# First group's weighing, square, scaling and first u block in halves; W2's mean ahead of group 1's sums

**Profiler page.** One profiled execution on the slowest core, in us unless ns is written; L12 is line 12 of the kernel. 1 busy time (PEld: TensorE's weight loads), 2 busy tenths in 40 slices (PEclk: granted clock), 3 DMA queues, 4 the chain that ended last, 5 costly groups with the idle time before them and its releaser, 6 DMA issues. The chain is left out here.

```text
span 539.1 us, 14048 instructions
## 1 busy us (share of the span) xinstructions
PE 526.5 (98%) x4126; PEld 491.5 (91%) x4126; DVE 441.6 (82%) x1051; ACT 441.2 (82%) x816; POOL 442.6 (82%) x487
## 2 busy tenths in 40 slices
PE   8999999999999999999999999999999999999992
PEld 7799999999999999999999999999999999999982
DVE  4777889878789887888978888988888978878887
ACT  4868898888899888898888888988888988887751
POOL 4688988888888888988889888888988888888553
PEclk9999999999999999999999999999999999999998
DMA  8144344334324334424423434413434423333112
GB/s 249 59 83 116 97 101 117 77 81 114 108 86 117 82 80 111 116 78 117 88 73 112 117 78 117 110 53 110 117 78 117 108 66 99 97 71 89 40 39 79
DMA packets 60777, 51.86 MB, mean 96 GB/s; under 512 B 6484, under 2 KB 56408, under 8 KB 60760
## 3 DMA queue, kind: packets, MB, share of 16 engines
q1 hardware_dynamic: 60760, 51.65, 36.4%
HBM read 34.80 MB, written 16.84 MB: 96 GB/s over the span
## 5 line engine op out<-in xcount | busy, mean ns | idle before, releaser
L1120 PE MATMUL ps_v<-w_hi,h_hi 128*128 128x258 f32 x512 | 134.9, 285 | 1.0 <-DVE w_lo L892 1.0
L1120 PE MATMUL ps_v<-w_lo,h_hi 128*128 128x256 f32 x512 | 132.4, 282 | 0.0
L533 ACT ACTIVATE h_sb<-hid,b_col 128x512 f32<-128x512 f32 x128 | 87.4, 683 | 47.4 <-PE hid L1087 47.3
L424 POOL TENSOR_TENSOR sq_pair<-h_sq 128x512 f32<-128x512 f32 x63 | 97.7, 1570 | 32.6 <-ACT h_sq L546 32.6
L1120 PE MATMUL ps_v<-w_hi,h_lo 128*128 128x258 f32 x512 | 104.9, 287 | 0.2 <-DVE h_lo L754 0.2
L1087 PE MATMUL hid<-u_hi,w_hi 128*128 128x512 f32 x256 | 102.9, 402 | 0.0
L1087 PE MATMUL hid<-u_hi,w_lo 128*128 128x512 f32 x256 | 99.8, 390 | 0.0
L1120 PEld LDWEIGHTS ps_v<-w_hi,h_hi 128*128 128x128 f32 x512 | 97.5, 190 | 1.2 <-DVE w_lo L892 1.2
L1120 PEld LDWEIGHTS ps_v<-w_lo,h_hi 128*128 128x128 f32 x512 | 96.3, 188 | 0.0
L602 ACT ACTIVATE out_sb<-z_sb,z_shift,z_rstd 128x256 f32<-128x256 f32 x120 | 62.5, 590 | 35.8 <-DVE z_shift L819 35.8
L754 DVE TENSOR_TENSOR h_lo<-h_sb,h_hi 128x1024 fp32r<-128x1024 f32 x64 | 86.2, 1347 | 3.6 <-ACT h_hi L541 3.0
(11 more groups left out here) (142 smaller groups left out, 1120.7 us busy)
## 6 DMA issues: line engine op xcount, KB each, us to landing
x_sb<-in_x SPq DMA_DIRECT2D x32, 512.0 KB, 6.1
out<-out_sb SPq DMA_DIRECT2D x30, 512.0 KB, 2.9
adj_sb<-in_adj SPq DMA_DIRECT2D x32, 256.0 KB, 5.9
d_inv_all<-d_inv_rows SPq DMA_DIRECT2D x30, 256.0 KB, 5.2
w_rows<-in_L_gnn_W SPq DMA_DIRECT2D x2, 512.0 KB, 5.6
out<-out_sb SPq DMA_DIRECT2D x3, 256.0 KB, 2.1
d_inv_rows<-d_inv SPq DMA_DIRECT2D x30, 2.0 KB, 1.4
gamma_all<-in_L_gnn_gamma SPq DMA_DIRECT2D x1, 256.0 KB, 7.0
```

Source lines behind the costliest of these rows:

```text
L424: nc.gpsimd.tensor_tensor(sq_pair[:, i], h_sq[:, 2 * i], h_sq[:, 2 * i + 1], ALU.add).then_inc(pair_ready, 1)
L533: nc.scalar.activation(h_sb[:, hb], ps_hid[hb % 2][:, :], ACT.Relu, bias=b1_col[:, hb:hb + 1]).then_inc(h_ready, 1)
L1120: last = nc.tensor.matmul(ps_v[:, b, 0:n], h[:, hb, nodes_b], w[:, hb, 0:n], start=(piece == 0 and i == 0), stop=(piece == 2 and i == 1))
```

**Timings so far.**

| | before |
|---|---|
| median of 3 runs | 541.19 us (541.16 to 541.85) |
| profiled execution, its own time | 540.91 us |
| span of the profiled execution | 539.1 us |
| PE busy in the span | 526.5 us (98%) |
| DVE, ACT, POOL busy | 441.6, 441.2, 442.6 us (82% each) |
| PE busy in 0 to 8, 8 to 14, 14 to 20, 20 to 26, 26 to 32 us | 8.00, 5.80, 6.00, 4.81, 6.00 us |
| PE busy in 32 to 48, 48 to 64, 64 to 80 us | 16.00, 16.00, 16.00 us |

**Task.**

```
def hypergraph_conv(x, adj, W, b):
    H = (adj != 0)                      # N x C x C
    w = adj.reshape(N, -1)[:, :C]       # first row of adj: weights of the edges
    xw = einsum('ncd,hd->nch', x, W)
    Dn = einsum('nce,ne->nc', H, w);  Dn = where(Dn > 0, 1 / Dn, 0)
    Be = H.sum(axis=1);               Be = where(Be > 0, 1 / Be, 0)
    m = Be[:, :, None] * einsum('nce,nch->neh', H, xw)
    return Dn[:, :, None] * einsum('nce,neh->nch', H, m) + b

h = layer_norm(relu(hypergraph_conv(x, adj, W1, b1)), gamma, beta)   # 256 -> 512
y = hypergraph_conv(h, adj, W2, b2) + x                              # 512 -> 256
out = _layernorm(x + y)
```

**Modification.** Four things are changed, all ahead of the second group.

1. DVE weighs the first group's transposed incidences in two halves of two graphs; PE squares each half into a bank of its own (`ps_adj`, `ps_y`); DVE scales each half into `at_sb`; and PE's first block of u waits for each half by itself.
2. DVE's first `w1_low` comes behind the scaling instead of ahead of it.
3. `mean_w2` on DVE comes ahead of group 1's `read_sums` and `inverses`. ACT centres W2 ahead of its third `h_block`, and `w2_hi` is copied ahead of the first `h_high`, the last `h_block` and `at_high`.
4. PE turns W2 ahead of the fourth `hidden` instead of behind it, and DVE makes `w2_lo` ahead of the first `h_low`.

```diff
@@ ACT, first_iteration
                 h_block(k, off, 1)
-                h_block(k, off, 2)
-                spread_columns(k, off + 1)
                 act.wait_ge(w2_meaning, 2)
                 for db in range(DB):
                     nc.scalar.activation(w2_centred[:, db], w2_scaled[:, db], ACT.Identity, bias=w2_mean[:, db:db + 1]
                                          ).then_inc(w2_centring, 1)
-                h_high(k, off, 0)
-                h_block(k, off, 3)
-                at_high(k, off)
+                h_block(k, off, 2)
+                spread_columns(k, off + 1)
                 act.wait_ge(w2_turned, 1)
                 for i in range(2):
                     nc.scalar.activation(w2_hi[:, 2 * i:2 * i + 2, 0:d_in], ps_v[:, 2 + i], ACT.Copy
                                          ).then_inc(w2_hi_ready, 1)
+                h_high(k, off, 0)
+                h_block(k, off, 3)
+                at_high(k, off)
                 copy_inc_t(k, off + 2)
@@ DVE, ahead of the loop
             dve.wait_ge(inc_t_ready, 1)
-            nc.vector.tensor_tensor(whole(0, 0, 1), whole(0, 0, 0), inv[:, 0:G4].unsqueeze(2).broadcast_to([P, G4, P]),
-                                    ALU.mult).then_inc(edge_inc_ready, 1)
+            for half in (slice(0, 2), slice(2, 4)):
+                nc.vector.tensor_tensor(whole(0, 0, 1)[:, half], whole(0, 0, 0)[:, half],
+                                        inv[:, half].unsqueeze(2).broadcast_to([P, 2, P]), ALU.mult
+                                        ).then_inc(first_weighed, 1)
+            dve.wait_ge(first_weighed, 2)
+            dve.sem_inc(edge_inc_ready, 1)
+            dve.wait_ge(d_copied, 1)
+            for i in range(2):
+
+                half, bank = slice(2 * i, 2 * i + 2), (ps_adj, ps_y)[i]
+                dve.wait_ge(first_squared, i + 1)
+                nc.vector.tensor_tensor(at_sb[:, 0, half], bank[:, 0:2 * P].rearrange("p (j i) -> p j i", i=P),
+                                        sq_all[:, 2 * i * P:2 * (i + 1) * P].rearrange("p (j i) -> p j i", i=P),
+                                        ALU.mult).then_inc(first_at, 1)
+            dve.wait_ge(first_at, 2)
+            dve.sem_inc(at_ready, 1)
             w1_low(0)
-            scale_at(0, 0)
             w1_low(1)
@@ DVE, first_iteration
+                mean_w2()
                 read_sums(k, off + 1)
                 inverses(k, off + 1)
-                mean_w2()
                 incidence(k, off + 2)
                 scale_at(k, off + 1)
                 incidence(k, off + 3)
-                h_low(k, off, 0)
                 dve.wait_ge(w2_hi_ready, 2)
                 for i in range(2):
                     nc.vector.tensor_tensor(w2_lo[:, 2 * i:2 * i + 2], ps_v[:, 2 + i].rearrange("p (a d) -> p a d", d=d_in),
                                             w2_hi[:, 2 * i:2 * i + 2, 0:d_in].bitcast(F32), ALU.subtract
                                             ).then_inc(w2_lo_ready, 1)
+                h_low(k, off, 0)
                 h_low(k, off, 1)
@@ PE, ahead of the loop
+            def square_first():
+
+                pe.wait_ge(sums_read, 1)
+                for i in range(2):
+                    pe.wait_ge(first_weighed, i + 1)
+                    for j in (2 * i, 2 * i + 1):
+                        last = nc.tensor.matmul((ps_adj, ps_y)[i][:, (j % 2) * P:(j % 2 + 1) * P], whole(0, 0, 0)[:, j],
+                                                whole(0, 0, 1)[:, j], start=True, stop=True)
+                    last.then_inc(first_squared, 1)
+                pe.sem_inc(s_done, 1)
+
+            def first_u(db):
+                pe.wait_ge(x_in[0], 16)
+                for j in range(G4):
+                    if db == 0 and j % 2 == 0:
+                        pe.wait_ge(first_at, j // 2 + 1)
+                    if db == 1 and j == 0:
+                        pe.wait_ge(at_ready, 1)
+                    last = nc.tensor.matmul(u_bank(0, 0, db)[:, j * P:(j + 1) * P], x_sb[:, 0, j, db * P:(db + 1) * P],
+                                            at_sb[:, 0, j], start=True, stop=True)
+                last.then_inc(u_done, 1)
...
             spread_d(0, 0)
-            square_incidence(0, 0)
+            square_first()
             turn_w1(1)
...
-            make_u(0, 0, 0)
-            make_u(0, 0, 1)
+            first_u(0)
+            first_u(1)
             turn_incidence(0, 1)
@@ PE, first_iteration
                 square_incidence(k, off + 1)
+                turn_w2()
                 hidden(k, off, 3)
-                turn_w2()
                 turn_incidence(k, off + 2)
```

More of the change, by code:

```diff
@@ L171, in hypergraph_block @@
         first_inc_ready = sem("first_inc_ready")
+        first_weighed = sem("first_weighed")
+        first_squared = sem("first_squared")
+        first_at = sem("first_at")
         third_inc_ready = sem("third_inc_ready")
```

**Forecast.** PE, hardly waiting from about 26 us, was taken to bound the kernel; of its start-up waits of 0.20, 0.99 and 0.20 us, most stays lost, leaving about 0.2 us less: 541.0 us, between 540.3 and 541.7.

**After the run.** Change in run time: +0.13%.

The changed kernel takes 541.99 us (median of 22 runs, 541.26 to 542.52), the kernel before beside it 541.12 us (22 runs, 540.73 to 541.98). The ratio is 1.0013, with a 95% interval of 1.0007 to 1.0019: slower by 0.13%, 0.87 us between the medians. The prediction was 541.0 us, between 540.3 and 541.7. The execution that was profiled took 541.45 us itself, span 539.7 us, and lies among the quicker ones of the changed kernel: the profiles hold 0.54 us of the 0.87 (539.7 beside 539.1 us), the other 0.33 us are in neither trace.

A forecast was written before the change was run, and what follows sets the result against it.

The forecast's parts named there:

- A microsecond of the start-up is a microsecond of the end, and nothing else of the change reaches the end: PE from about 26 us: hardly waits until the last group, so start-up savings reach the end one for one.
- The mean of W2 fits into DVE's wait and costs nothing: DVE before group 1's sums: mean done about 15.45 us, sums read at 15.55 before, within a 2.15 us wait.
- the way to a slower kernel: Start-up: gamma 1 us later holds up group 1's sums by 0.95 us, 542.1 us; over 0.2% slower had chance 0.04.
- The halves let u begin 0.25 us sooner: PE's first u: scaling by halves lets it begin some 0.25 us before 9.99, once W1 and b1 are turned.
- The second `h_hi` and `h_lo` bind once W2 is turned sooner: PE's first W2 products: W2 turned about 1.5 us sooner, but PE then needs these; second `h_hi` starts about 23.1 us.
- The wait of 0.99 us for `w_lo`: PE at the first products with W2: this wait goes when W2 is turned about 1.5 us sooner.
- The gain put on it: PE's products with the second `h_lo`, at 25.69 us before, were to start 0.1 to 0.3 us sooner.

The follow-up runs named there:

- the halves alone: Only the first group's halved weighing, square, scaling and first u put into the kernel before, W2's order unchanged; 541.40 us, ratio 0.9993.
- A run meant to take this wait away by itself: The changed kernel with W2 multiplied by itself instead of gamma, so `w_scaled` does not wait for gamma; 541.94 us, ratio 1.0005 to the kernel before.
- W2's order alone: Only the new order of W2's mean, centring, turning and splitting put into the kernel before, first group's work whole; 541.60 us, ratio 0.9997.

**Why the prediction was wrong.**

The change made the kernel 0.13% slower (541.12 to 541.99 us), where 0.2 us less was forecast. The main cause, as far as the profiles hold it, is in the steady groups, which the change does not touch: 26 of them took 418.28 us before and 418.67 to 419.03 us in two profiles of the changed kernel. In the two profiles compared these groups make 0.39 of 0.54 us; the other 0.33 us of the 0.87 between the medians lie in neither trace. The second cause is in the start-up, whose gain of 0.25 us was given back to gamma's arrival.

**A microsecond of the start-up is a microsecond of the end, and nothing else of the change reaches the end: wrong, and the step that failed.** It was read from the fact that PE hardly waits in the steady groups. But PE needs `v_lo` there, the low part of v, and in the changed kernel it waits for it in every second group, by 0.02 to 0.1 us, too short for the list of waits. In the kernel before, `v_lo` has a lead: it starts 5.99 us behind PE's turning of the squares in the second group, and PE waits only where it starts 6.24 us behind, from about the 24th group on. In the changed kernel the lead is used up by the third, and a group takes 16.103 to 16.116 us instead of 16.088.

What sets the lead is how POOL and DVE meet. POOL sums the squared hidden rows (`sq_pair`) and works its list without a stop to the next `h_rstd`, the factors that turn the hidden rows into v; DVE makes v and `v_lo` behind that; and where DVE's work falls beside the next `sq_pair`, it sets how long that takes. In all eight profiles the second group's `sq_pair` begins 10.49 to 10.50 us behind the first turned squares. It takes 2.90 or 2.91 us in the two that keep the lead, with the next `v_lo` at 5.99 us; 3.18 us in one, with 6.20; and 3.29 us in the other five, with 6.32 or 6.33. That the meeting makes the difference is read from these rows, and not tested by itself.

What lengthens it in the changed kernel is an accident of the instruction count: DVE's list pauses for 0.48 us ahead of the 64th entry recorded for it, and four entries more put that pause ahead of `h_var`, which POOL waits for. With only four idle semaphore increments added to the kernel before, the pause moved in the same way, the 26 groups took 418.96 us, and the kernel 541.92 us beside 541.55. The interval of that ratio, 0.9998 to 1.0020, just takes in no change, and the halves alone lost the lead in their profile (418.96 us) but took 541.40 us beside 541.55; so the loss in the groups is shown by the traces, and what it is worth in the medians is not. Nor is the pause the only way: with ten increments in the changed kernel, which hid it in another wait, `h_rstd` came as early as in the kernel before (2.41 us behind the turned squares), but DVE's `v_lo` 0.26 us earlier than there, `sq_pair` took the 3.18 us, and the groups 418.82.

**The mean of W2 fits into DVE's wait and costs nothing: too narrow.** The forecast put the mean into DVE's wait of 2.15 us ahead of group 1's sums. It took POOL's end of `w_scaled`, 14.03 us, as one number, and left 0.1 us between the mean and the sums. It hangs on a load: POOL began at 11.01 to 12.15 us over seven profiles that use gamma. With the mean ahead of the sums, and the halves ahead of that, each 0.1 us behind some 11.4 us delays the rest by about 0.1 us: 11.25, 11.66 and 11.87 us gave first turned squares at 30.67, 30.94 and 31.18 (30.84 before). The halves alone, with the mean behind the sums, had them at 30.59 although POOL began latest there, and took 541.40 us beside 541.55. Gamma was named as the way to a slower kernel, but with 1 us and as an exception; 0.3 us in an ordinary run is enough to turn the start-up's gain into a loss. A run meant to take this wait away by itself met another one and does not bear on it.

**The halves let u begin 0.25 us sooner: right.** The first u started at 9.68 us for 9.99, and alone the halves kept 0.25 us up to the first turned squares.

**The second `h_hi` and `h_lo` bind once W2 is turned sooner: right.** The wait of 0.99 us for `w_lo` went, and 0.50 us for `h_hi` and 0.33 us for `h_lo` came. The gain put on it did not come: the products with the second `h_lo`, forecast 0.1 to 0.3 us ahead of 25.69 us, started at 25.80, with group 1's sums held up as above. W2's order alone took 541.60 us beside 541.55.

The parts do not add up: alone, the halves (541.40) and W2's new order (mean ahead of the sums, W2 turned and split sooner; 541.60) lie within 0.15 us of the kernel before, together they lose 0.75 to 0.87 us. A reading that fits the traces is that the halves bring the loss of the lead and pay for it with their early start, which W2's order then takes away; that sum was read from single profiles, and not measured by itself.

**What to carry to other kernels.**

An engine that is 98% busy may still wait, too briefly for a list of waits, for results of other engines whose round is 0.1% longer and starts with a lead: before counting a gain at the start as a gain at the end, see how far ahead of its use each such result arrives, and whether that lead shrinks from group to group. A reordering that puts a load's result ahead of a wait needs slack for the load's spread over several runs, not for the one arrival in the profile. And where the first instructions of an engine's list set such a lead, compare a change with a control that only adds as many idle instructions.

**What the runs showed of the hardware.**

DVE's list paused for 0.48 us ahead of the 64th entry that the trace records for it, with its inputs there, in seven of the eight kernels; in the eighth a wait of 2.34 us hides the place. Four entries more moved it by four in the work. In the seven, the trace has a transfer of 8 KB that it counts as instructions 0.90 to 1.21 us behind the end of the pause (34.55 us before, 34.41 after); in the eighth, where ten increments bring the 64th entry ahead and no other list differs from the changed kernel's, it begins at 26.97 us. So a load of instructions moves with DVE's list; what DVE waits for in the pause no run shows. The Trainium skill, "Runtime: NRT & Kernel Launch", section "Instruction fetch mechanics", says that an engine's instructions are refilled in blocks of 256 and that crossing a block is mostly hidden; whether this pause is such a refill no run here shows, and it was not hidden.

DVE's incidence of one group took 0.42 us by itself and 0.93 us beside POOL's scaling of W2; POOL's two `sq_pair` took 2.91 to 3.29 us, with the moment at which DVE's work met them. The Trainium skill, "SBUF — State Buffer", section "SBUF: two separate sides", says that DVE and GpSimd share one pair of ports as an exclusive lock, which a GpSimd operation and a DVE operation in a two-port mode or with two SBUF inputs hold against each other until they end. The trace agrees in that both engines' operations lengthen when they meet; that this lock is the reason no run here shows.
